# Cross-attention softmax: one exponential per unit from SBUF, or eight per-head exponentials from PSUM with bias and sum

## The diff under test

VectorE takes the negated maximum and multiplies it by the scale in a second, small instruction (`peak8`). ScalarE reads the scores straight from PSUM, one head (77 columns) at a time, with `peak8` as per-partition bias, writes the exponentials into SBUF and gives the sum of each head as second result (`accum_out`). ScalarE, no longer VectorE, now frees the `work` slot. VectorE's SM job is the reciprocal alone, into a tile of its own.

```diff
@@ -663,7 +665,7 @@
             def normalise(layer, k):
                 e = e2[:, k % 4, 0:HALF].rearrange("p (h c) -> p h c", c=S)
                 pool.wait_ge(rsum_done, deep.count("SM", layer, k))
-                pool.tensor_tensor(e, e, rsum[:, k % 2, :].unsqueeze(2).to_broadcast([P, H // 2, S]),
+                pool.tensor_tensor(e, e, rrec[:, k % 2, :].unsqueeze(2).to_broadcast([P, H // 2, S]),
                                    ALU.mult).then_inc(p_done, 1)
 
             for what, layer, i, u in deep.jobs:
@@ -1264,9 +1266,14 @@
                         act.activation(u_all[:, i, u, :], w[:, :, :].rearrange("p a n -> p (a n)")[:, 0:CH * P],
                                        ACT.Copy).then_inc(work_free[it.slot], 1)
                     elif what == "S":
-                        act.wait_ge(work_free[it.slot], it.free())
-                        act.activation(e2[:, i % 4, 0:HALF], e2[:, i % 4, 0:HALF], ACT.Exp,
-                                       scale=HB ** -0.5).then_inc(exped, 1)
+                        act.wait_ge(peaked, deep.nth[job] + 1)
+                        if i >= 2:
+                            act.wait_ge(rsum_done, deep.count("SM", layer, i - 2))
+                        for h in range(H // 2):
+                            ins = act.activation(e2[:, i % 4, h * S:(h + 1) * S], work[it.slot][:, h // 4, (h % 4) * S:(h % 4 + 1) * S],
+                                                 ACT.Exp, scale=HB ** -0.5, bias=peak8[:, i % 2, h:h + 1],
+                                                 accum_out=rsum[:, i % 2, h:h + 1])
+                        ins.then_inc(work_free[it.slot], 1)
                     elif what == "PT":
                         act.wait_ge(st2_full, deep.st_count("PT", layer, i))
                         act.activation(pts[:, i % 2, :], st[:, :, :].rearrange("p a n -> p (a n)")[:, 0:CH * P],
@@ -1484,21 +1491,21 @@
                     dve.wait_ge(scaled, n)
                 dve.transpose(dr2[:], rden[:].unsqueeze(2).to_broadcast([P, T // 32, 32])).then_inc(den_done, 1)
 
-            def shift_cross(it, layer, k):
+            def peak_cross(it, layer, k):
                 w = filled(it)[:, :, 0:4 * S].rearrange("p a (h c) -> p a h c", c=S)
-                top = peak[:].rearrange("p (a h) -> p a h", a=2)
-                link(dve.tensor_reduce(top, w, AX.X, ALU.max))
-                if k >= 4:
-                    dve.wait_ge(st2_full, deep.st_count("PT", layer, k - 4))
-                dve.tensor_tensor(e2[:, k % 4, 0:HALF].rearrange("p (a h c) -> p a h c", a=2, c=S), w,
-                                  top.unsqueeze(3).to_broadcast([P, 2, 4, S]), ALU.subtract).then_inc(work_free[it.slot], 1)
+                top = peak[:, k % 2].rearrange("p (a h) -> p a h", a=2)
+                link(dve.tensor_reduce(top, w, AX.X, ALU.max, negate=True))
+                if k >= 2:
+                    before = deep.item("S", layer, k - 2)
+                    dve.wait_ge(work_free[before.slot], before.free())
+                dve.tensor_scalar(peak8[:, k % 2, :], peak[:, k % 2, :], HB ** -0.5, None, ALU.mult).then_inc(peaked, 1)
 
             def sum_cross(layer, k):
-                dve.wait_ge(exped, deep.count("S", layer, k))
+                it = deep.item("S", layer, k)
+                dve.wait_ge(work_free[it.slot], it.free())
                 if k >= 2:
                     dve.wait_ge(p_done, deep.count("SM", layer, k - 2))
-                link(dve.tensor_reduce(rsum[:, k % 2, :], e2[:, k % 4, 0:HALF].rearrange("p (h c) -> p h c", c=S), AX.X, ALU.add))
-                dve.reciprocal(rsum[:, k % 2, :], rsum[:, k % 2, :]).then_inc(rsum_done, 1)
+                dve.reciprocal(rrec[:, k % 2, :], rsum[:, k % 2, :]).then_inc(rsum_done, 1)
 
             def deep_part():
                 for job in deep.jobs:
@@ -1537,7 +1544,7 @@
                                           g_hi[:, :, pair].bitcast(F32).rearrange("p b (h c) -> p h b c", h=2),
                                           ALU.subtract).then_inc(work_free[it.slot], 1)
                     elif what == "S":
-                        shift_cross(it, layer, i)
+                        peak_cross(it, layer, i)
                     elif what == "SM":
                         sum_cross(layer, i)
                     elif what == "F":
```

More of the change, by code:

```diff
@@ L409, in program @@
         newton = sb("newton", [P, B, 3, QT])
-        peak = sb("peak", [P, H // 2])
+        peak = sb("peak", [P, 2, H // 2])
+        peak8 = sb("peak8", [P, 2, H // 2])
+        rrec = sb("rrec", [P, 2, H // 2])
         rsum = sb("rsum", [P, 2, H // 2])
@@ L512, in program @@
         ghi_done = sem("ghi_done")
-        exped = sem("exped")
+        peaked = sem("peaked")
         rsum_done = sem("rsum_done")
```

## The computation

```python
q = (xq @ wq).reshape(b, sq, H, DH)
k = (xkv @ wk).reshape(b, sk, H, DH)
v = (xkv @ wv).reshape(b, sk, H, DH)
score = jnp.einsum('bqhd,bkhd->bhqk', q, k) * DH ** (-0.5)
w = jax.nn.softmax(score, axis=-1)
o = jnp.einsum('bhqk,bkhd->bqhd', w, v).reshape(b, sq, INNER)
return o @ wo + bo
```

## Baseline

| | |
|---|---|
| time, median of 3 | 1198.97 us (1196.26 to 1202.91) |
| the profiled execution: its time, its span | 1196.44 us, 1194.6 us |
| PE busy | 983.6 us (82%) |
| DVE busy | 642.2 us (54%) |
| ACT busy | 494.4 us (41%) |
| POOL busy | 343.8 us (29%) |
| first and last start of the exponential of these units | 705.7 us, 1153.6 us |

### One profiled run, no edit

One profiled execution on the slowest core, in us unless ns is written; L12 is line 12 of the kernel. 1 busy time (PEld: TensorE's weight loads), 2 busy tenths in 40 slices (PEclk: granted clock), 3 DMA queues, 4 the chain that ended last, 5 costly groups with the idle time before them and its releaser, 6 DMA issues.

```text
span 1194.6 us, 13959 instructions
## 1 busy us (share of the span) xinstructions
PE 983.6 (82%) x5520; PEld 583.3 (49%) x5520; DVE 642.2 (54%) x1059; ACT 494.4 (41%) x754; POOL 343.8 (29%) x205
## 2 busy tenths in 40 slices
PE   3798897687677578999979977777899997988786
PEld 2455454344444334555544557644455554455764
DVE  6555522432342436666665547744666666554773
ACT  2145454455254333444434433423444443542341
POOL 5000000000000224655543443302465553344330
PEclk9788898789878979999999988988999999998899
DMA  4000000000005000000000004000000000000000
GB/s 153 1 1 2 1 1 1 2 2 1 1 1 159 27 1 1 1 2 1 1 1 1 1 1 132 1 0 1 1 1 1 1 1 1 1 1 1 1 1 18
DMA packets 11163, 15.59 MB, mean 13 GB/s; under 512 B 843, under 2 KB 9132, under 8 KB 10844
## 3 DMA queue, kind: packets, MB, share of 16 engines
q1 hardware_dynamic: 11100, 14.71, 4.0%
HBM read 13.99 MB, written 0.52 MB: 12 GB/s over the span
## 4 chain that ended last, share of the span: by engine, by line
PE 64%; DVE 20%; ACT 10%; issue 5%; POOL 1%; DMA 1%; DVEq 0%; POOLq 0%; ACTq 0%
PE st L921 9%; PE oacc L935 9%; PE work L880 6%; PE work L724 4%; PE work L897 3%; PE oacc L954 3%; PE st L818 3%; DVE mneg L1400 3%; PE oacc L838 3%; PE work L1034 2%; PE work L887 2%; PE work L789 2%; DVE mneg L1524 2%; PE oacc L1022 2%; PE work L906 2%
## 5 line engine op out<-in xcount | busy, mean ns | idle before, releaser
L1524 DVE TENSOR_REDUCE mneg<-work 128x2 f32<-128x1024 f32 x128 | 155.7, 1220 | 81.5 <-PE work L897 80.6
L1216 ACT ACTIVATE probs<-st 128x1024 f32<-128x1024 f32 x128 | 131.1, 1024 | 105.5 <-PE st L921 105.5
L648 POOL TENSOR_TENSOR psum<-psum,probs 128x1024 f32<-128x1024 f32 x64 | 151.1, 2361 | 80.8 <-ACT probs L1216 77.6
L935 PE MATMUL oacc<-probs,v 128*64 128x512 f32 x512 | 138.2, 618 | 0.0
L648 POOL TENSOR_TENSOR psum<-probs 128x1024 f32<-128x1024 f32 x32 | 75.9, 2370 | 206.9 <-ACT probs L1216 206.9
L1193 ACT ACTIVATE prob<-st 77x512 f32<-77x512 f32 (+4 forms) x192 | 85.6, 488 | 74.1 <-PE st L822 55.2
L629 POOL MEMSET mrow<- 128x1024 f32 x1 | 1.0, 956 | 367.8 <-PE work L740 367.8
L1400 DVE TENSOR_REDUCE mneg<-work 128x2 f32<-128x256 f32 (+2 forms) x96 | 75.0, 813 | 48.8 <-PE work L792 33.4
L1520 DVE TENSOR_TENSOR lo<-work,hi 128x1024 fp32r<-128x1024 f32 x32 | 39.2, 1225 | 97.5 <-ACT hi L1243 97.5
L880 PE MATMUL work<-hT,wa 128*128 128x512 f32 x128 | 73.7, 705 | 15.0 <-DVE rden L1481 13.6
L897 PE MATMUL work<-hi 64*128 64x512 f32 x256 | 64.2, 500 | 7.3 <-DVE lo L1520 4.1
(11 more groups left out here) (182 smaller groups left out, 1939.6 us busy)
## 6 DMA issues: line engine op xcount, KB each, us to landing
wts<-wts_in SPq DMA_DIRECT2D x2, 1152.0 KB, 9.4
rows<-rows_in SPq DMA_DIRECT2D x1, 896.0 KB
w_l2m<-wts_in SPq DMA_DIRECT2D x1, 768.0 KB, 10.0
w_l3m<-wts_in SPq DMA_DIRECT2D x1, 768.0 KB, 4.2
wts<-wts_in SPq DMA_DIRECT2D x1, 640.0 KB, 5.9
x_res<-x_in SPq DMA_DIRECT2D x1, 512.0 KB, 4.1
wa<-l2saq SPq DMA_DIRECT2D x1, 512.0 KB, 3.6
wa<-l2sak SPq DMA_DIRECT2D x1, 512.0 KB, 4.4
```

Source lines behind the costliest of these rows:

```text
L648: pool.tensor_tensor(total, one, probs2[:, u], ALU.add).then_inc(pair_added, 1)
L935: mm = pe.matmul(oacc[h * HB:(h + 1) * HB, 0, :], v2[:, s % 2, u, h * HB:(h + 1) * HB], probs2[:, u, h, :], start=(u == 0), stop=(u == QT ...
L1216: act.activation(probs2[:, u], st[:, :, :], ACT.Exp, scale=HB ** -0.5).then_inc(st2_taken, 1)
L1524: dve.tensor_reduce(mneg[:, u, 0:HB + 1:HB], w[:, :, :], AX.X, ALU.max, negate=True).then_inc(work_free[it.slot], 1)
```

## Timing with the edit

The edit hardly moved the run time (+0.33%).

The changed kernel takes 1203.76 us (median of 20 runs) beside 1198.96 us before (20 runs): ratio 1.0033, 95% interval 1.0017 to 1.0048, so about 4 us slower. The forecast was 12 us slower.

The account below looks back on a forecast made before the run. ScalarE was to become the limit at 4.0 us a unit instead of 2.93; per layer, 6.4 us lost in steady units, 1.9 regained beside norms, 1.5 added: +6, +12 for two layers, 1211 us, range 1198 to 1232.

Parts of the forecast that it names:

- The loop as the limit of the steady units: Cross-attention's two-unit loop of 5.87 us loses 0.81 and 0.72, gains 0.2 of scaling and 3.4 of exponentials: 7.9 us.
- The price of a head: ScalarE's exponential of 77 columns with bias: 0.24 us, fetching its sum 0.1 to 0.2 more; eight about 3.4 us.
- ScalarE as the new limit: In cross-attention ScalarE needs 3.4 + 0.60 = 4.0 us a unit instead of 2.93; six steady units lose 6.4 us a layer.
- VectorE's relief: About 1.4 us of VectorE freed per unit; the three or four units beside a norm get back about 1.9 us.
- The longer exponential ahead of the transposed norm: Ahead of the transposes of the norm in cross-attention, the longer exponential adds 1.5 us a layer.
- within 0.5% of the time before: Outcome for the whole kernel: time changes by no more than 0.5% either way; chance 0.24.

## Afterwards

### Why the forecast had the sign and not the size

Main cause: the eight exponentials stand in the loop that sets the time of the steady units, and they take longer than what they replace. That loop runs from a maximum over the scaling, the exponentials, the copy of older probabilities, transposes, product and next scores to the maximum two units on. From the end of the maximum to the copy of the probabilities the loop had 0.81 us of subtraction and 0.72 us of exponential; it now has 0.18 us of scaling and 2.56 us of exponentials, and a round of two units takes 7.09 us instead of 5.87. With one exponential in place of the eight, the sum back on VectorE and all else as changed, the round fell to 5.3 us and the kernel to 0.9928 of the time before, 12.6 us below the changed kernel: the splitting with its sums turns a gain of 8.7 us into a loss of 4. Of that, eight exponentials in place of one, with VectorE taking the sum both times, cost about 7 us, and letting ScalarE give the sums another 11, while taking the sum off VectorE gives back about 5 (each 3 us either way).

- **The loop as the limit of the steady units: right.** The forecast took subtraction and exponential (0.81 and 0.72 us) out of a loop of 5.87 us and put in 0.2 us of scaling and the heads. With the measured 2.41 us of heads that sum gives 6.95 us, and the trace has 7.09. The six steady units (those with no layer norm between them) of the first cross-attention lost 3.65 us, 0.61 us each; the forecast said 1.07 each, 6.4 us, because of the next two steps.
- **The price of a head: mis-sized, by 1 us in eight.** I took 0.24 us for a head and 0.1 to 0.2 for its sum, a guess without a row; eight of these are 2.7 to 3.5 us, and I went on with 3.4, near the upper end. Measured: 0.209 us without the sum, 0.301 with it, 2.41 us for eight up to the copy behind them. The length of such a row (347 ns, and 228 ns for the fetch) is no price, since the next one starts before it ends.
- **ScalarE as the new limit: wrong.** The forecast had it busy for 4.0 us a unit. 2.41 us and the copy's 0.60 are 3.0 us a unit, below the 3.54 us of half a round; the loop stayed the limit.
- **VectorE's relief: the step that failed most.** The change takes subtraction and sum, 1.4 us a unit net, off VectorE. I gave that 1.9 us a layer, only for the three or four units between which VectorE also computes a layer norm. The three units beside the norm became 3.37 and 3.75 us shorter, and the stretch to the maximum of the fifth unit another 2.03 and 2.43: 5.4 and 6.2 us a layer. With VectorE's sum put back in addition the kernel took 1.0078 of the time before, about 5 us more than as changed, and the three units beside the norm took 11.99 us in both stages, between 13.9 before and 10.5 and 10.1 as changed: about half of the relief there is the sum's, the other half remains with the subtraction gone. Of the gain at the start 1.26 and 2.25 us remain in that run. No run puts the subtraction back alone, so its share is argued from what is left over.
- **The longer exponential ahead of the transposed norm: right.** +1.5 us expected; that stretch, 9.53 us before, became 1.69 and 1.08 us longer. With one exponential in place of the eight it took 9.06 and 9.41 us.
- **What was left out.** The last unit's exponential is on the path too: 1.65 us in each stage, for a stalled scaling of 0.64 us and 2.56 us of heads in place of 1.53. And the scaling, entered as 0.2 us, takes 0.6 to 0.85 us on the chain in places where GpSimd is in a pass. Without the scaling the kernel took 0.9976 of the time before, 6.8 us less than as changed (3.5 us either way).

So the forecast's losses, 6.4 + 1.5 = 7.9 us a layer, came out at 7.0 and 8.2. That they agree is luck: too much in the steady units stood against nothing for the last one, and 1.4 us of the 8.2 are a round at a lower clock (see the end). Its gains, 1.9, came out at 5.4 and 6.2. That is why 12 us became 4, within 0.5% of the time before, a case to which the forecast gave a chance of 0.24. The net of 4 us is no single price: taking out the splitting with its sums, or the scaling alone, brought the kernel below the time before by the point estimates (for the scaling alone not clear of the noise, 0.9952 to 1.0001).

### What to carry to other kernels

Price a split by what stands in the loop that closes: the exponential held up the copy behind it for 0.67 us as one instruction over 616 columns, 1.67 us cut into eight, and 2.41 us with the eight sums, and that was paid in every round, whatever it took off an engine that did not close the loop. Take start-to-start distances and not lengths for rows that overlap. And list every place where the relieved engine was the limit with the same care as the places where the new work is, since here the two sums nearly cancelled.

### What the runs showed that I had not expected

**The price of a ScalarE sum.** The second result is an instruction of its own in the trace, 228 ns long on average. It moves the next exponential back by only 0.09 us: eight heads take 1.67 us up to the copy without it and 2.41 us with it.

**A tiny VectorE instruction held by GpSimd.** The scaling of 8 columns has a median of 172 ns and a maximum of 851 in the kernel as changed. Its timeline at unit 4, first GpSimd's row, then VectorE's:

```profile
725.12 1.29 POOL L656 TENSOR_TENSOR x_res<-x_res,rows 128x512 f32<-128x512 f32 x1 [3.47 <-DVE z L1459]
...
725.78 0.65 DVE L1501 TENSOR_SCALAR peak<-peak 128x8 f32<-128x8 f32 x1
...
726.46 0.74 DVE L1497 TENSOR_REDUCE peak<-work 128x8 f32<-128x616 f32 x1
```

The scaling ends at 726.43 us, with the pass of GpSimd (726.41); the maximum behind it, from PSUM, takes its usual time beside the next pass. In this trace nine of the 32 scalings start inside a GpSimd pass, and each ends 0.02 to 0.04 us behind that pass; the other 23 take 0.17 us. Written with two tiles as inputs it stalled alike (817 ns at most). The Trainium skill, page "SBUF — State Buffer", section "SBUF: two separate sides", says that a VectorE instruction in a two-port mode, or with two SBUF inputs against a GpSimd instruction that reads SBUF, and GpSimd share one pair of ports under an exclusive lock. This case's traces agree: both forms of the scaling, SBUF to SBUF, end with GpSimd's pass.

**TensorE's clock in a round.** In the second cross-attention of the kernel as changed the first steady round took longer. Busy time by engine, and the granted clock, of that round and the next (stretch, us, PE, PEld, DVE, ACT, POOL; clock, DMA share, GB/s):

```profile
1124.15:1132.65 8.50, 5.40 (x33) 5.18 (x32) 2.40 (x7) 6.20 (x34) 2.43 (x2) 0.80 0.00 0
1132.65:1139.73 7.08, 5.17 (x42) 4.70 (x40) 2.26 (x7) 6.04 (x34) 2.44 (x2) 1.00 0.00 1
```

At a mean granted clock of 0.80 (the lower level, 1.2 GHz, for a part of it) the round takes 8.50 us, at 1.00 it takes 7.08. This explains 1.4 of the 1.8 us by which the six steady units of that stage lost more than those of the first. In the stretch ahead of it (1115.00 to 1124.15 us) TensorE was busy for 5.79 of 9.15 us, at 0.81. The kernel before has 1.00 in the same round of both stages. The run without scaling has such a round (8.48 us at 0.80) in the first stage and none in the second. With one trace of each kernel it stays open how often that happens.
